# Layer 0's sums begin with zero, x is added later by VectorE, and one cast moves to VectorE

**Profile.** The page is one execution under the profiler, slowest core; times in us unless marked ns, Lnnn a source line. Parts: engine busy times, 40 slices in busy tenths (PEclk is TensorE's granted clock), DMA queues, the critical chain, the costliest instruction groups (busy, mean ns, idle before and its releaser), DMA issues.

```text
span 836.2 us, 11420 instructions
## 1 busy us (share of the span) xinstructions
PE 775.3 (93%) x3734; PEld 629.5 (75%) x3734; DVE 637.1 (76%) x1126; ACT 449.3 (54%) x809; POOL 360.0 (43%) x382
## 2 busy tenths in 40 slices
PE   7879998888999999798599999999999999999995
PEld 5556665555679999677377878787778998989895
DVE  7779999898989826388599999999986372626255
ACT  4879998888854403211377777787763121111122
POOL 7777777777600000023677777777730000000011
PEclk9999999999999999989799999999999999999998
DMA  8999988888630050014578888888831220200011
GB/s 227 318 300 305 274 265 261 245 250 242 197 102 1 1 202 0 1 38 144 173 250 298 265 257 259 258 260 265 261 115 39 76 76 1 76 1 1 1 51 72
DMA packets 49389, 134.38 MB, mean 161 GB/s; under 512 B 8265, under 2 KB 8521, under 8 KB 48944
## 3 DMA queue, kind: packets, MB, share of 16 engines
q0 software_dynamic: 26720, 87.58, 34.2%
q1 hardware_dynamic: 22116, 45.59, 17.0%
q10 hardware_dynamic: 492, 0.45, 0.2%
HBM read 128.47 MB, written 5.12 MB: 160 GB/s over the span
## 4 chain that ended last, share of the span: by engine, by line
PE 57%; POOL 11%; DVE 11%; DMA 10%; issue 7%; ACT 3%; SPq 0%; DVEq 0%; POOLq 0%; ACTq 0%
PE banks L519 39%; POOL raw L448 11%; PE banks L546 9%; DMA raw<-in_x,src_sb 6%; PE banks L576 3%; PE banks L577 3%; DVE msg_lo L1115 3%; DVE raw L1123 2%; DMA x_in<-in_x 2%; DMA raw<-table_dram,src_sb 2%; DVE hot L1109 1%; ACT banks L854 1%; DVE attr_lo L1038 1%; PE banks L590 1%; PE banks L599 1%
## 5 line engine op out<-in xcount | busy, mean ns | idle before, releaser
L448 POOL DMA_INDIRECT raw<-in_x,src_sb x167 | 168.9, 1011 | 54.2 <-issue 43.9
L448 POOL DMA_INDIRECT raw<-table_dram,src_sb x167 | 162.8, 975 | 61.1 <-issue 36.6
L470 POOL TENSOR_TENSOR moments<-moments,minus_half 128x1 f32<-128x1 f32 x32 | 20.3, 636 | 304.0 <-DVE moments L1258 304.0
L1123 DVE TENSOR_TENSOR raw<-banks,raw 128x512 f32<-128x512 f32 x168 | 114.3, 681 | 21.5 <-PE banks L546 16.9
L854 ACT ACTIVATE banks<-raw 128x512 f32<-128x512 f32 x166 | 99.0, 597 | 58.6 <-DMA raw<-table_dram,src_sb 33.5
L898 ACT ACTIVATE msg_hi<-raw 128x512 fp32r<-128x512 f32 x168 | 104.8, 624 | 31.9 <-DVE raw L1123 29.1
L1115 DVE SCALAR_TENSOR_TENSOR msg_lo<-raw,msg_hi 128x512 fp32r<-128x512 f32 x168 | 114.3, 680 | 6.3 <-ACT msg_hi L898 6.1
L576 PE MATMUL banks<-msg_hi,hot 128*128 128x512 f32 x293 | 115.9, 395 | 0.8 <-DVE agg L1138 0.4
L577 PE MATMUL banks<-msg_lo,hot 128*128 128x512 f32 x293 | 114.6, 391 | 0.0
L546 PE MATMUL banks<-We_hi,attr 97*128 97x512 f32 x167 | 86.4, 517 | 17.2 <-ACT banks L854 15.4
L1115 DVE SCALAR_TENSOR_TENSOR msg_lo<-banks,msg_hi 128x512 fp32r<-128x512 f32 x125 | 84.7, 678 | 1.4 <-ACT msg_hi L898 1.3
(11 more groups left out here) (171 smaller groups left out, 1726.1 us busy)
## 6 DMA issues: line engine op xcount, KB each, us to landing
attr_sb<-in_attr SPq DMA_DIRECT2D x84, 128.0 KB, 4.5
attr_sb<-in_attr SPq DMA_DIRECT2D x42, 256.0 KB, 4.0
Wg_raw<-in_Wg SPq DMA_DIRECT2D x3, 1536.0 KB, 6.2
raw<-in_x,src_sb POOLq DMA_INDIRECT x167, 4.9
raw<-table_dram,src_sb POOLq DMA_INDIRECT x167, 4.1
x_in<-in_x SPq DMA_DIRECT2D x5, 512.0 KB, 14.4
rows<-in_x SPq DMA_DIRECT2D x1, 2560.0 KB, 12.2
table_dram<-table_sb SPq DMA_DIRECT2D x9, 256.0 KB, 2.0
```

Of the source, the lines that this page charges most:

```text
L448: pool.indirect_dma_start(rows_of(L, t), None, tables[L], bass.IndirectOffsetOnAxis(ap=src_sb[:, t:t + 1], axis=0)).then_inc(gathered[t % ...
L470: nc.gpsimd.tensor_tensor(moments[:, slot * 4 + 2:slot * 4 + 3], moments[:, slot * 4 + 1:slot * 4 + 2], minus_half[:, 0:1], ALU.pow).then_ ...
L1123: nc.vector.tensor_tensor(rows_of(L, t), edge_bank(t), rows_of(L, t), ALU.add).then_inc(added[L], 1)
```

**Timings so far.**

| what | us |
|---|---|
| median of 3 runs | 835.72 |
| lowest and highest | 833.18, 836.67 |
| the profiled execution | 837.82 |
| its span in the trace | 836.2 |
| TensorE busy | 775.3 (93%) |
| VectorE busy | 637.1 (76%) |
| ScalarE busy | 449.3 (54%) |
| GpSimd busy | 360.0 (43%) |

**Computes.**

```python
N, E, H, ED = (1250, 21250, 512, 64)
src, dst = (edge_index[0], edge_index[1])
msg = relu(x[src] + edge_attr @ W_e + b_e)
aggr = segment_sum(msg, dst, num_segments=N)
h = (1.0 + eps) * x + aggr
h = silu(bn(h @ W1 + b1, g1, beta1))
h = h @ W2 + b2
y = silu(bn(h, g2, beta2))
x = layernorm(x + y)
# layer 1: messages over the same edges (edge_attr of 128), their sums, a GRU step, batch norm,
# then layernorm(x + result)
```

**Change tried.**

`agg` is filled with zero by VectorE at the start. The blocks of x are turned every fourth step from step 12 on, and VectorE adds (1 + eps) x to `agg` (one operation for each block) in order with the windows. The loads of x and of W1 are issued at later chunks and further apart. The 64 rows of `attr_1` are cast by VectorE straight from the loaded features, where ScalarE did it. The count of edges outside their windows comes a few steps earlier.

```diff
--- before.py
+++ after.py
@@ -35,7 +35,11 @@
 
 SUM_LAG = 2
 
-TURN_X = 3
+X_CHUNK, X_APART = 6, 4
+W1_CHUNK, W1_APART = 27, 3
+TURN_X, TURN_APART = 2 * X_CHUNK, X_APART
+
+COUNT_LEFT, LEFT_FLAG = 6, 9
 
 
 BE_HI, BE_LO, WITH_BE = 64, 96, 97
@@ -228,7 +232,8 @@
         x_in_done = [sem(f"x_in_done{q}") for q in range(XQ)]
         pool_consts, dst_ready, base_ready, base_copied = map(sem, ("pool_consts", "dst_ready", "base_ready", "base_copied"))
         left_ready, left_counted, flag_ready = map(sem, ("left_ready", "left_counted", "flag_ready"))
-        eps_ready, x_turned, agg_start, agg_zero = map(sem, ("eps_ready", "x_turned", "agg_start", "agg_zero"))
+        eps_ready, x_turned, agg_start, agg_zero, agg_clear = map(
+            sem, ("eps_ready", "x_turned", "agg_start", "agg_zero", "agg_clear"))
         we_split, w1_split, w2_split = map(sem, ("we_split", "w1_split", "w2_split"))
         agg_done, agg_high, agg_low = ([sem(f"{n}{L}") for L in range(2)] for n in ("agg_done", "agg_high", "agg_low"))
         mlp_mm, mlp_out, silu_done, s_split = map(sem, ("mlp_mm", "mlp_out", "silu_done", "s_split"))
@@ -305,6 +310,19 @@
             i = t // 2
             return place_bank[i % PLACE_BANKS] if odd(t) else add_bank[i % ADD_BANKS]
 
+        def x_block(step):
+
+            b = (step - TURN_X) // TURN_APART
+            return b if (step - TURN_X) % TURN_APART == 0 and 0 <= b < BLOCKS else None
+
+        def windows_before(b):
+
+            return len([g for g in range(GROUPS) if last_step(g) + SUM_LAG + ADD_AFTER < TURN_X + TURN_APART * b + 1])
+
+        def blocks_before(g):
+
+            return len([b for b in range(BLOCKS) if TURN_X + TURN_APART * b + 1 <= last_step(g) + SUM_LAG + ADD_AFTER])
+
         def last_step(g):
 
             return (min(TILES, (g + 1) * GROUP) - 1) // 2
@@ -358,11 +376,11 @@
             sp.wait_ge(add_mm[0], 1)
             for c in range(RING, CHUNKS):
                 load_chunk(0, c)
-                q = c - RING
-                if q < XQ:
+                q = (c - X_CHUNK) // X_APART
+                if (c - X_CHUNK) % X_APART == 0 and 0 <= q < XQ:
                     sp.dma_start(x_in[:, q * XB:(q + 1) * XB, :], by_block[:, q * XB:(q + 1) * XB, :]).then_inc(x_in_done[q], 16)
-                k = c - 3 * RING
-                if 0 <= k < KD:
+                k = (c - W1_CHUNK) // W1_APART
+                if (c - W1_CHUNK) % W1_APART == 0 and 0 <= k < KD:
                     sp.dma_start(W1_raw[:, k, :], W1[k * P:(k + 1) * P, :]).then_inc(w1_in, 16)
             load_leftover_attr(0)
 
@@ -605,6 +623,7 @@
                 pe.wait_ge(x_in_done[b // XB], 16)
                 if b == 0:
                     pe.wait_ge(base_copied, 1)
+                    pe.wait_ge(flag_ready, 1)
                 else:
 
                     pe.wait_ge(agg_start, b)
@@ -618,16 +637,16 @@
                     if j < STEPS:
                         for t in step_tiles(j):
                             edge_product(L, t)
-                    if L == 0 and j == TURN_X + BLOCKS + 1:
+                    if L == 0 and j == LEFT_FLAG - 1:
                         pe.wait_ge(left_ready, 1)
-                        pe.wait_ge(agg_start, BLOCKS)
+                        pe.wait_ge(base_copied, 1)
                         nc.tensor.matmul(misc[0:1, 16:17], left_n[:, 0:1], ones[:, 0:1], start=True,
                                          stop=True).then_inc(left_counted, 1)
                     if 0 <= j - SUM_LAG < STEPS:
                         for t in step_tiles(j - SUM_LAG):
                             sum_product(L, t)
-                    if L == 0 and 0 <= j - TURN_X < BLOCKS:
-                        turn_x(j - TURN_X)
+                    if L == 0 and x_block(j) is not None:
+                        turn_x(x_block(j))
                     for g in range(GROUPS):
                         if last_step(g) + SUM_LAG + TURN_AFTER == j:
                             turn_window(L, g)
@@ -868,8 +887,6 @@
 
                     act.wait_ge(add_mm[L], chunk_done(c - RING))
                 copy((attr_hl, attr_hi)[L][:, c % RING, :], attr[L][:, c % RING, :]).then_inc(attr_high[L], 1)
-                if L == 0:
-                    copy(attr_1[0:ED0, c % RING, :], attr[0][0:ED0, c % RING, :]).then_inc(attr_high[0], 1)
 
             def place(L, t):
 
@@ -897,15 +914,6 @@
                 to = msg_whole if whole(L, t) else msg_hi[L]
                 nc.scalar.activation(to[:, t % MSG, :], edge_bank(t) if odd(t) else rows_of(L, t),
                                      ACT.Relu).then_inc(relued[L], 1)
-
-            def start_sums(b):
-
-                r = rows_in(b)
-                act.wait_ge(x_turned, b + 1)
-                if b == 0:
-                    act.wait_ge(eps_ready, 1)
-                nc.scalar.activation(agg[0][:, :, b * P:b * P + r], feature_major(start_bank)[:, :, 0:r], ACT.Identity,
-                                     scale=one_eps[:, 0:1]).then_inc(agg_start, 1)
 
             def edges(L):
                 if L == 1:
@@ -921,9 +929,6 @@
                         place(L, 2 * j + 3)
                     if 2 * j < TILES:
                         message_high(L, 2 * j)
-                    if L == 0 and 0 <= j - TURN_X < BLOCKS:
-                        start_sums(j - TURN_X)
-
                     if odd(j) and 2 <= (j + 3) // 2 < CHUNKS:
                         high_features(L, (j + 3) // 2)
                     for g in range(GROUPS):
@@ -1058,6 +1063,8 @@
                 nc.vector.tensor_scalar(any_left[0:1, :], misc[0:1, 16:17], 0.0, None, ALU.is_gt).then_inc(flag_ready, 1)
 
 
+            for k in range(KD):
+                nc.vector.memset(agg[0][:, k, :], 0.0).then_inc(agg_clear, 1)
             dve.wait_ge(dst_in, 16)
             nc.vector.tensor_copy(dst_f[:, :], dst_i[:, :]).then_inc(dst_ready, 1)
             dve.wait_ge(pool_consts, 6)
@@ -1090,8 +1097,15 @@
 
             def low_features(L, c):
 
-                dve.wait_ge(attr_high[L], (c + 1) * (2, 1)[L])
                 s = c % RING
+                if L == 0:
+
+                    dve.wait_ge(attr_in[0][s], (c // RING + 1) * 32)
+                    if c >= RING:
+
+                        dve.wait_ge(add_mm[0], chunk_done(c - RING))
+                    nc.vector.tensor_copy(attr_1[0:ED0, s, :], attr[0][0:ED0, s, :])
+                dve.wait_ge(attr_high[L], c + 1)
                 if L == 0:
                     i = low_part(attr_hl[ED0:P, s, :], attr[0][ED0:P, s, :], attr_hl[ED0:P, s, :])
                 else:
@@ -1127,13 +1141,16 @@
 
                 first_node = dve.value_load(base_i[0:1, g:g + 1], min_val=0, max_val=N - P)
                 if g == 0 and L == 0:
-                    dve.wait_ge(agg_start, BLOCKS)
+                    dve.wait_ge(agg_clear, KD)
                 elif g == 0:
                     dve.wait_ge(agg_zero, KD + 1)
                 dve.wait_ge(window_turned[L], g + 1)
                 if g:
 
                     dve.wait_ge(window_added[L], g)
+                if L == 0:
+
+                    wait(dve, agg_start, blocks_before(g))
                 here = agg[L][:, :, bass.ds(first_node, P)]
                 nc.vector.tensor_tensor(here, feature_major(sum_bank[g % 2]), here, ALU.add).then_inc(window_added[L], 1)
                 if L == 1:
@@ -1143,11 +1160,21 @@
                     here = deg_r[0:2, bass.ds(first_node, P)]
                     nc.vector.tensor_tensor(here, degree_bank[0:2, 0:P], here.bitcast(F32), ALU.add).then_inc(degree_added, 1)
 
+            def add_x(b):
+
+                r = rows_in(b)
+                dve.wait_ge(x_turned, b + 1)
+                if b == 0:
+                    dve.wait_ge(eps_ready, 1)
+                    dve.wait_ge(agg_clear, KD)
+                wait(dve, window_added[0], windows_before(b))
+                here = agg[0][:, :, b * P:b * P + r]
+                nc.vector.scalar_tensor_tensor(here, feature_major(start_bank)[:, :, 0:r], one_eps[:, 0:1], here, ALU.mult,
+                                               ALU.add).then_inc(agg_start, 1)
+
             def add_step(L, g):
 
-                step = last_step(g) + SUM_LAG + ADD_AFTER
-
-                return max(step, TURN_X + BLOCKS) if L == 0 and g == 0 else step
+                return last_step(g) + SUM_LAG + ADD_AFTER
 
             W1_FIRST = 2
 
@@ -1187,10 +1214,12 @@
                         low_features(L, (j + 2) // 2)
                     if odd(j) and (j + 1) // 2 < CHUNKS:
                         one_hots(L, (j + 1) // 2)
-                    if L == 0 and j == 6:
+                    if L == 0 and j == COUNT_LEFT:
                         count_left()
-                    if L == 0 and j == TURN_X + BLOCKS + 3:
+                    if L == 0 and j == LEFT_FLAG:
                         left_flag()
+                    if L == 0 and x_block(j - 1) is not None:
+                        add_x(x_block(j - 1))
```

**Effect.** New time over old: 1.0063, so slower.

The changed kernel takes 839.69 us (median of 6 runs, 838.14 to 840.77); the kernel before takes 835.18 us (6 runs, 832.65 to 836.75). The ratio is 1.0063 with a 95% interval of 1.0044 to 1.0082: slower by about 0.6%, or 4.5 us between the medians. The profiled execution took 838.8 us, its span is 837.2 us.

What follows compares the result with a forecast made beforehand. GpSimd and VectorE together were taken to bound layer 0. 20.9 us of new VectorE work against 23.0 us idle, 4 to 6 us of it unfillable, ends layer 0 2 to 4 us later: 838.5 us, range 830 to 847 us.

Steps and rivals of the forecast that it cites:

- VectorE would get about 20.9 us of new work: Layer 0, VectorE: 42 casts at 0.35 us and ten additions at 0.62 us, overlap taken off, add 20.9 us.
- Some 4 to 6 of VectorE's 23.0 idle microseconds can't be filled: VectorE, 20 to 236 us: first gathers and dependent end steps keep 4 to 6 us idle; layer 0 ends 2-4 us later.
- The base: Kernel before, 20 to 236 us: VectorE idle for 10.4 + 0.8 + 7.4 + 4.4 = 23.0 us.
- the likeliest class: Whole kernel: within 0.5% of the time before, chance 0.43, against 0.20 for faster and 0.37 for slower.
- GpSimd had lost 8.6 us to buffers not yet released: GpSimd's gathers, layer 0: 5.2 us lost to VectorE's unreleased buffers, 3.4 us to ScalarE's copies; 8.6 us caps any gain.
- ScalarE's relief is no gain by itself: ScalarE, layer 0: loses 42 casts and ten starts of the sums at 0.679 us, but already has room.
- Taking x out of the crowded stretch: Layer 0: moves x (2.6 MB) and removes TensorE's waits for it, 9.7 us on weight loads, overlapping other waits.
- A saturated VectorE releases buffers too late for GpSimd to catch up: Layer 0: late buffer release by VectorE keeps GpSimd from collecting its lost 8.6 us.
- The other side: Layer 0 rival: casts slow GpSimd's gather issue, VectorE without slack delays every message, no stall is won back; 844 us.

Runs made afterwards that it cites:

- the first trace: The kernel before, unchanged: the trace of an execution of 837.82 us, longer than all of its six timed runs; first dense product at 236.8 us.
- the quick one: The kernel before, unchanged, traced a second time: an execution of 831.94 us, first dense product at 233.4 us.

**Why the prediction was right in its range and side, and where it was off.**

**The cause.** The 42 casts that moved to VectorE make the kernel slower. With the casts alone put back on ScalarE the changed kernel took 834.44 us, a ratio of 0.9978 to the kernel before, in place of 1.0063. With the casts alone moved in the kernel before, it took 839.63 us, a ratio of 1.0052. They act in two ways, which end layer 0 at nearly the same time: VectorE is full, and GpSimd's gathers take longer. Which of the two makes how much of the 4.5 us, the runs don't separate.

The first way is shown by a dose. With every cast made twice, 12.7 us of added VectorE time made layer 0 longer by 12.6 us. The trace shows the same at the level of single instructions. In the changed kernel VectorE's operations start one right behind the other, here in the timeline from 100 us on (start us, us, engine, line, operation):

```profile
100.35 0.68 DVE L1123 TENSOR_TENSOR hot<-iota_f,in_window 128x512 fp32r<-128x512 f32 x1
...
100.95 0.69 DVE L1137 TENSOR_TENSOR raw<-banks,raw 128x512 f32<-128x512 f32 x1
...
101.55 0.68 DVE L1129 SCALAR_TENSOR_TENSOR msg_lo<-raw,msg_hi 128x512 fp32r<-128x512 f32 x1
...
102.15 0.41 DVE L1107 CAST attr<-attr_sb 64x512 fp32r<-64x512 f32 x1
...
102.57 0.69 DVE L1043 TENSOR_TENSOR attr_hl<-attr_sb,attr_hl 64x512 fp32r<-64x512 f32 x1
...
103.29 0.69 DVE L1155 TENSOR_TENSOR agg<-banks,agg 128x512 f32 x1
```

Starts lie 0.60 us apart (0.42 us after the cast, 0.72 us after the low part of the features). Add these distances over the loop, from the first to the last addition of a product, each kind of operation at its tenth percentile, and what is left is time in which VectorE did not run at its pace (all worked out from starts in the traces):

| kernel | loop us | packed work | left over | first addition at | first dense product at |
|---|---|---|---|---|---|
| before, execution of 837.82 us | 214.3 | 187.1 | 27.2 | 15.25 | 236.8 |
| before, execution of 831.94 us | 210.9 | 187.1 | 23.8 | 15.28 | 233.4 |
| changed | 214.0 | 210.2 | 3.8 | 17.34 | 238.5 |
| changed, all casts back | 209.8 | 193.3 | 16.5 | 16.35 | 233.7 |
| changed, half of the casts back | 208.7 | 202.0 | 6.7 | 16.90 | 233.2 |
| changed, casts twice | 225.6 | 223.4 | 2.2 | 18.00 | 251.1 |
| changed, zero fill on ScalarE | 213.3 | 210.2 | 3.1 | 16.77 | 237.3 |
| before, with the casts moved | 216.1 | 203.9 | 12.2 | 15.79 | 239.1 |

The second way is in the same traces. A gather takes 0.95 us where nothing holds it. Here is what the 167 gathers take beyond that in sum, when the last one is issued, and how far behind it the last addition of a product starts (us):

| kernel | beyond 0.95 us | last gather at | addition behind it |
|---|---|---|---|
| before, execution of 837.82 us | 10.7 | 224.3 | 5.3 |
| before, execution of 831.94 us | 9.1 | 220.7 | 5.5 |
| changed | 14.3 | 225.3 | 6.0 |
| changed, all casts back | 9.9 | 220.8 | 5.3 |
| changed, half of the casts back | 9.4 | 220.2 | 5.4 |
| changed, casts twice | 10.3 | 231.0 | 12.6 |
| changed, zero fill on ScalarE | 13.4 | 224.7 | 5.4 |
| before, with the casts moved | 15.1 | 226.3 | 5.6 |

In all of these kernels but the changed one and the one with casts made twice, the last addition comes 5.3 to 5.6 us behind the last gather: there the gathers set the end of the loop. The changed kernel's gathers never waited for a buffer. They alone would have let its last addition start at 230.6 to 230.9 us (an estimate, 225.3 us and 5.3 to 5.6 us); it started at 231.3 us. So in this trace VectorE came last, by 0.4 to 0.7 us, and the gathers alone would have brought most of the delay. The kernel before with the casts moved points the same way: 12.2 us are left over on VectorE, and its gathers are the longest of all. Why the gathers are long in the three kernels with 42 casts on VectorE, and not with half or twice as many, was not tested.

The Trainium skill, in "Perfetto Trace Analysis", section "Optimizing Scalar/DVE Operations", says that when VectorE is saturated it may make sense to offload work to ScalarE. The change does the reverse of that, and these runs agree: with all casts or half of them given back to ScalarE the changed kernel took 834.44 and 834.74 us in place of 839.69 us.

**Point by point.**

- *VectorE would get about 20.9 us of new work, from 42 casts and ten additions.* By busy time that held: 213.4 us against 193.0 us between 20 and 236 us, 20.4 us more. By starts it is 25.3 us: 18.8 us for the 40 casts inside the loop and 6.5 us of additions. The prediction took 0.35 us for a cast and 0.62 us for an addition; from start to start they take 0.47 and 0.65 us in the mean, so both were put too low.
- *Some 4 to 6 of VectorE's 23.0 idle microseconds can't be filled, so layer 0 ends 2 to 4 us later.* Only 2.6 us stayed idle, and layer 0 ended 1.8 us later than in the first trace. But that sum had no term for the start. The zero fill (4.4 us) and two casts that VectorE makes ahead of the first product moved the first addition from 15.25 to 17.34 us; with the fill and without the casts it started at 16.35 us. These 2.1 us are the whole of the 1.8 us; the loop itself is as long as in that slow execution of the kernel before (214.0 and 214.3 us).
- *The base.* The sum was built on a trace of an execution of 837.82 us, while the median is 835.18 us. In an execution of 831.94 us the loop is 3.4 us shorter and the first dense product starts at 233.4 us. Against such an execution the change costs 5.1 us. In it VectorE is idle for 19.0 us (216 less 197.0 us), not 23.0 us, so less idle time was there to fill. That is the mis-sized term. The measured 839.69 us lies 1.2 us over the forecast 838.5 us and in the range of 830 to 847 us, but the likeliest class, within 0.5%, was just missed (ratio 1.0063). That the figure came so near is in part luck: too much idle time to fill and no term for the start made the forecast low, and the 4 to 6 us of idle time that can't be filled, 2.6 us in the trace, made it high.
- *GpSimd had lost 8.6 us to buffers not yet released, and these were the ceiling of a gain.* That was a misreading. The 8.6 us are 21 idle times before a gather, and GpSimd pauses 0.3 us before every gather, also where it waits for nothing (`POOL raw L448 <- issue: 43.9, 144, 0.3`, in the view of its waits in the kernel before). Of the 21, one was longer, 2.4 us. So about 2.1 us were lost in that execution, and none in the quick one, where the longest is 0.3 us.
- *ScalarE's relief is no gain by itself.* It held: in the changed kernel ScalarE waited 39.9 us for VectorE's additions.
- *Taking x out of the crowded stretch.* TensorE's waits for x of 9.7 us went away, and with the casts on ScalarE the rest of the change brings a ratio of 0.9978 (0.9958 to 0.9999), so 0.2%. It is small because GpSimd's gather issue is the next limit, which idle time filled on VectorE doesn't move: with all casts back the last gather is issued at 220.8 us, with half of them at 220.2 us, and at 220.7 us in the quick execution of the kernel before.
- *A saturated VectorE releases buffers too late for GpSimd to catch up.* That step was wrong for the changed kernel. GpSimd never waited for a buffer in it. Its last gather was still later, at 225.3 us against 220.7 us in the quick execution of the kernel before, as its gathers themselves were longer: what they take beyond 0.95 us apiece adds up to 14.3 us, against 9.1 us. Only with the casts made twice did VectorE hold back the buffers (some 9.7 us of real waiting).
- *The other side: the casts also slow the gather issue, 844 us.* Its mechanism came true in good part, and its size did not. The last gather is issued 4.6 us later than in the quick execution of the kernel before, and VectorE is without slack. But the two delays don't add up, since the later limit alone counts. Between 60 and 200 us an addition started 8.4 to 11.4 us after its gather was issued, so gathered rows lay waiting for VectorE; at the last one the distance is 6.0 us, and VectorE has all but caught up. How much of the 4.5 us would remain with undisturbed gathers and the casts on VectorE was not tried.

**What to carry to other kernels.**

Before moving work from an engine that is not the bound, add the new time to the receiver's own start-to-start pace over the stretch: two limits that lie a few microseconds apart (here VectorE's 210.2 us and a loop of about 209 us with the gathers undisturbed) can swap places with a few dozen small casts, and half of the move can be free where all of it is not. Then look whether the moved work lengthens what the other limit is made of, as it did the gathers here. Busy shares near 90% hide how little room that is. Take the base from several executions, or from one near the median: the stalls that the change is to fill may be those of a slow one. Count what the change puts ahead of the loop, as an engine that is full in the loop has little to make it up with. And before calling an idle time a wait, see how long the same engine pauses where it waits for nothing.

**What the runs showed that was not expected.**

Gathers on GpSimd get longer beside operations of VectorE that take both inputs from SBUF, the memory beside the engines. In the changed kernel most gathers take 0.95 us, and 1.46 to 1.47 us where one begins 0.05 us behind the start of the low part of the features (ten times in the loop). The timeline at 108.8 us:

```profile
108.76 0.69 DVE L1043 TENSOR_TENSOR attr_hl<-attr_sb,attr_hl 64x512 fp32r<-64x512 f32 x1
108.81 1.47 POOL L466 DMA_INDIRECT raw<-in_x,src_sb  x1 [0.30 <-issue]
...
110.58 1.01 POOL L466 DMA_INDIRECT raw<-in_x,src_sb  x1 [0.30 <-issue]
...
111.89 0.95 POOL L466 DMA_INDIRECT raw<-in_x,src_sb  x1 [0.30 <-issue]
```

The same was seen at 27.3, 60.3 and 160.9 us, each 1.47 us. Gathers that overlap one of the loop's casts take 0.94 to 1.25 us in this kernel, so a cast holds them less. The Trainium skill's "SBUF — State Buffer", section "SBUF: two separate sides", tells of a pair of ports that VectorE and GpSimd share as an exclusive lock, which a VectorE operation with two SBUF inputs takes against a GpSimd operation that reads SBUF. This trace agrees for a gather, which reads its indices there.

Making every cast twice did not make this worse (mean gather 1.009 us, and 3 gathers over 1.25 us, against 17 in the changed kernel). There GpSimd waits for buffers, so its gathers may start at other points of VectorE's order. What this contention costs does not follow the number of casts alone; that it hangs on how the two engines fall into step is my reading, which no run tested.
